# Moving weight roundings on ScalarE and VectorE, and the scaling of the first expert outputs, in a vision tower with a routed expert layer

### Which function is being tuned?

```python
# h: 16 images x 37 tokens x 192, after patch embedding and one attention layer
x = layernorm(h).reshape(-1, 192)                    # 592 tokens
probs = softmax(x @ router_w.T)
weights, sel = top_k(probs, 2)                       # 2 of 8 experts
# every token through its two experts, w1: 192x768, w2: 768x192, float32
ys = gelu(toks @ w1[e]) @ w2[e]
out[token] += ys * weight
h = h + out
```

### What does the change do?

Three roundings, of w2 of expert 3 and of w1 part 0 and w2 of expert 4, stand ahead of `take_high(1)` on ScalarE, and the later ones are dealt over the blocks in another way, on VectorE too. To allow another order of the parts, `w_high` and `w_split` become three semaphores each. For blocks 0 and 1 (`b < LATE_GATE`) the down product uses the three-product form of the last block, so that ScalarE has no `y_low` to take, and VectorE makes y with the gate in one operation. VectorE takes the gates in `combine` for all blocks; the scaling on GpSimd is gone. The gates of blocks 0 to 3 are made at block 1 and not 2. `turn_rows(4)` stands ahead of `down(2)`, and ScalarE and VectorE take that row ahead of their weight parts.

```diff
@@ GpSimd @@
                 if b < FIRST:
                     where = tag_rows[:, b, 0:1].bitcast(I32)
-                    pool.wait_ge(gate_ready, 1)
-                    nc.gpsimd.tensor_scalar(y[:, b, :], y[:, b, :], slot_gate[:, b:b + 1], None, ALU.mult).then_inc(y_scaled, 1)
-                    pool.wait_ge(y_scaled, b + 1)
@@ ScalarE @@
             def scale_low(b):
+                if b < LATE_GATE:
+                    return
                 act.wait_ge(down_done, b + 1)
-                if b < FIRST:
-                    nc.scalar.copy(y_low[:, b % 2, :], tokP[:, b % 2, D:2 * D]).then_inc(y_low_done, 1)
-                    return
-                act.wait_ge(gate_ready, b - FIRST + 2)
+                act.wait_ge(gate_ready, max(b - FIRST, -1) + 2)
                 nc.scalar.activation(y_low[:, b % 2, :], tokP[:, b % 2, D:2 * D], ACT.Copy, scale=slot_gate[:, b:b + 1]).then_inc(y_low_done, 1)
...
             take_high(0)
+            split_expert(3, (2,))
+            split_expert(4, (0,))
             gelu(0)
+            split_expert(4, (2,))
             take_high(1)
-            split_expert(3, (2,))
-            WEIGHTS = {0: ((4, 0), (4, 1)), 1: ((4, 2), (5, 0), (5, 1)), 2: ((5, 2), (6, 0)), 3: ((6, 1), (6, 2)), 4: ((6, 3),),
-                       5: ((7, 0), (7, 1)), 6: ((7, 2), (7, 3))}
+            WEIGHTS = {0: ((4, 1), (5, 0)), 1: ((5, 1), (5, 2)), 2: ((6, 0),), 3: ((6, 1), (6, 2)), 4: ((6, 3),),
+                       5: ((7, 0), (7, 1)), 6: ((7, 2),), 7: ((7, 3),)}
             for b in range(NB):
...
                 if b + 1 < NB:
                     gelu(b + 1)
+                if b + 2 == FIRST:
+                    take_row_high(FIRST)
                 for e, part in WEIGHTS.get(b, ()):
...
-                if b + 2 == FIRST:
-                    take_row_high(FIRST)
@@ TensorE @@
-                    if b == NB - 1:
+                    if b == NB - 1 or b < LATE_GATE:
...
+                if b + 2 == FIRST:
+                    turn_rows(FIRST)
                 down(b)
-                if b + 2 == FIRST:
-                    turn_rows(FIRST)
@@ VectorE @@
             def combine(b):
-                if b == NB - 1:
-                    dve.wait_ge(down_done, NB)
-                    dve.wait_ge(stored[b % 2], 16 * ((b - 4) // 2 + 1))
+                if b == NB - 1 or b < LATE_GATE:
+                    dve.wait_ge(down_done, b + 1)
+                    dve.wait_ge(gate_ready, 1)
+                    if b >= 4:
+                        dve.wait_ge(stored[b % 2], 16 * ((b - 4) // 2 + 1))
                     nc.vector.tensor_scalar(y[:, b % 4, :], tokP[:, b % 2, 0:D], slot_gate[:, b:b + 1], None, ALU.mult).then_inc(y_ready, 1)
                     return
...
-                nc.vector.scalar_tensor_tensor(out=y[:, b % 4, :], in0=tokP[:, b % 2, 0:D], scalar=slot_gate[:, b:b + 1] if b >= FIRST else 1.0,
+                nc.vector.scalar_tensor_tensor(out=y[:, b % 4, :], in0=tokP[:, b % 2, 0:D], scalar=slot_gate[:, b:b + 1],
                                                in1=y_low[:, b % 2, :], op0=ALU.mult, op1=ALU.add).then_inc(y_ready, 1)
...
-            WEIGHTS = {0: ((2, 2), (3, 0), (3, 1)), 1: ((3, 2), (4, 0), (4, 1)), 2: ((4, 2), (5, 0)), 3: ((5, 1), (5, 2), (6, 0)),
-                       4: ((6, 1), (6, 2)), 6: ((7, 0),), 7: ((7, 1),), 8: ((7, 2),)}
+            WEIGHTS = {0: ((2, 2), (3, 0), (3, 1)), 1: ((3, 2), (4, 0), (4, 1)), 2: ((4, 2),), 3: ((5, 0), (5, 1)), 4: ((5, 2),),
+                       5: ((6, 0), (6, 1)), 6: ((6, 2),), 7: ((7, 0),), 8: ((7, 1),), 9: ((7, 2),)}
             for b in range(NB):
                 hidden_low(b)
-                if b >= 1:
+                if b >= LATE_GATE:
                     combine(b - 1)
-                if b == 2:
-                    first_gates()
-                if b + 2 < NB and b + 2 > FIRST:
+                if b + 2 < NB and b + 2 >= FIRST:
                     take_row_rest(b + 2)
                 for e, part in WEIGHTS.get(b, ()):
                     low(e, part)
-                if b + 2 == FIRST:
-                    take_row_rest(FIRST)
+                if b == LATE_GATE - 1:
+                    first_gates()
+                    combine(0)
```

More of the change, by code:

```diff
@@ L77 @@
 SUM_ROWS = TP + 128
+LATE_GATE = 2
 SPREAD = NB - 3
@@ L255, in vit_tower @@
         prefix_ready = sem("prefix_ready")
-        w_high = sem("w_high")
-        w_split = sem("w_split")
+        w_high = [sem(f"w_high{part}") for part in range(3)]
+        w_split = [sem(f"w_split{part}") for part in range(3)]
         w_rows = sem("w_rows")
@@ L328, in vit_tower @@
         tags_landed = sem("tags_landed")
-        y_scaled = sem("y_scaled")
         gather_done = sem("gather_done")
@@ L555, in high @@
                 if part == 0:
-                    nc.scalar.copy(ew[:, e, W_H:W_L], w_raw[e][:, W_L:W_M]).then_inc(w_high, 1)
+                    nc.scalar.copy(ew[:, e, W_H:W_L], w_raw[e][:, W_L:W_M]).then_inc(w_high[0], 1)
                 elif part == 1:
                     if e > 1:
-                        act.wait_ge(w_split, 3 * e - 4)
-                    nc.scalar.copy(w_round[:, e % 2, :], w_raw[e][0:64, W_M:W_2]).then_inc(w_high, 1)
+                        act.wait_ge(w_split[1], e - 1)
+                    nc.scalar.copy(w_round[:, e % 2, :], w_raw[e][0:64, W_M:W_2]).then_inc(w_high[1], 1)
                 else:
-                    nc.scalar.copy(ew2[:, e, :, 0, :], w2_raw[e][:, :, 1, :]).then_inc(w_high, 1)
+                    nc.scalar.copy(ew2[:, e, :, 0, :], w2_raw[e][:, :, 1, :]).then_inc(w_high[2], 1)
             def proj_high_part(i):
@@ L1002, in low_or_high @@
             def low_or_high(b, j, part):
+                if b == 0:
+                    return ew2[:, 0, j, part, :]
                 return ew2[:, bass.ds(chosen[b], 1), j, part:part + 1, :].rearrange("p e k d -> p (e k d)")
@@ L1018, in up @@
                     e = NEEDED.index(b)
-                    pe.wait_ge(w_split, 3 * e + 2)
+                    pe.wait_ge(w_split[0], e + 1)
+                    pe.wait_ge(w_split[1], e + 1)
                     if e in (0, 1, 4, 5):
@@ L1043, in down @@
                 if b in NEEDED:
-                    pe.wait_ge(w_split, 3 * NEEDED.index(b) + 3)
+                    pe.wait_ge(w_split[2], NEEDED.index(b) + 1)
                 if b >= 2:
@@ L1102, in _ @@
                     choose(b + 2)
-                down(b)
                 if b + 2 == FIRST:
                     turn_rows(FIRST)
+                down(b)
             spread_out(NB - 2)
@@ L1201, in low @@
             def low(e, part):
-                dve.wait_ge(w_high, 3 * e + part + 1)
+                dve.wait_ge(w_high[part], e + 1)
                 if part == 0:
                     nc.vector.tensor_tensor(ew[:, e, W_L:W_M], w_raw[e][:, W_L:W_M], ew[:, e, W_H:W_L].bitcast(F32),
-                                            ALU.subtract).then_inc(w_split, 1)
+                                            ALU.subtract).then_inc(w_split[0], 1)
                 elif part == 1:
                     nc.vector.tensor_tensor(ew[0:64, e, W_M:W_2], w_raw[e][0:64, W_M:W_2], w_round[:, e % 2, :].bitcast(F32),
-                                            ALU.subtract).then_inc(w_split, 1)
+                                            ALU.subtract).then_inc(w_split[1], 1)
                 else:
                     nc.vector.tensor_tensor(ew2[:, e, :, 1, :], w2_raw[e][:, :, 1, :], ew2[:, e, :, 0, :].bitcast(F32),
-                                            ALU.subtract).then_inc(w_split, 1)
+                                            ALU.subtract).then_inc(w_split[2], 1)
             dve.wait_ge(pool_const, 6)
@@ L1427, in make_spread @@
                 if k == 0:
-                    dve.wait_ge(w_split, 3 * E)
+                    dve.wait_ge(w_split[1], E)
                 elif k == 2:
@@ L1450, in combine @@
             def combine(b):
-                if b == NB - 1:
-                    dve.wait_ge(down_done, NB)
-                    dve.wait_ge(stored[b % 2], 16 * ((b - 4) // 2 + 1))
+                if b == NB - 1 or b < LATE_GATE:
[3 more added lines that the diff above has]
+                        dve.wait_ge(stored[b % 2], 16 * ((b - 4) // 2 + 1))
                     nc.vector.tensor_scalar(y[:, b % 4, :], tokP[:, b % 2, 0:D], slot_gate[:, b:b + 1], None, ALU.mult).then_inc(y_ready, 1)
                     return
-                dve.wait_ge(y_low_done, b + 1)
+                dve.wait_ge(y_low_done, b + 1 - LATE_GATE)
                 if b >= 4:
                     dve.wait_ge(stored[b % 2], 16 * ((b - 4) // 2 + 1))
-                nc.vector.scalar_tensor_tensor(out=y[:, b % 4, :], in0=tokP[:, b % 2, 0:D], scalar=slot_gate[:, b:b + 1] if b >= FIRST else 1.0,
+                nc.vector.scalar_tensor_tensor(out=y[:, b % 4, :], in0=tokP[:, b % 2, 0:D], scalar=slot_gate[:, b:b + 1],
```

### What does the profiler show before the change?

The page is one execution under the profiler, slowest core; times in us unless marked ns, Lnnn a source line. Parts: engine busy times, 40 slices in busy tenths (PEclk is TensorE's granted clock), DMA queues, the critical chain, the costliest instruction groups (busy, mean ns, idle before and its releaser), DMA issues.

```text
span 166.8 us, 3599 instructions
## 1 busy us (share of the span) xinstructions
PE 156.8 (94%) x1237; PEld 148.3 (89%) x1237; DVE 120.7 (72%) x323; ACT 98.9 (59%) x206; POOL 73.3 (44%) x75
## 2 busy tenths in 40 slices
PE   7999999999999999997989879999999999999992
PEld 7887787899999998886979869899999999999982
DVE  1056687884676799899869999996598555558873
ACT  3061368997771236689386996877945555554500
POOL 8114117930000146116776869996143333336440
PEclk9999999999999999999999999999999999999999
DMA  5999998000000007999992442224323332226303
GB/s 179 302 393 387 380 431 284 3 4 2 2 4 0 4 0 252 380 375 376 378 371 80 90 120 28 24 24 51 72 25 52 49 50 24 28 24 143 118 4 109
DMA packets 16852, 23.43 MB, mean 140 GB/s; under 512 B 1739, under 2 KB 14107, under 8 KB 16803
## 3 DMA queue, kind: packets, MB, share of 16 engines
q1 hardware_dynamic: 14370, 20.87, 37.1%
q0 software_dynamic: 2464, 2.33, 9.8%
HBM read 20.41 MB, written 5.71 MB: 157 GB/s over the span
## 4 chain that ended last, share of the span: by engine, by line
PE 62%; DVE 23%; ACT 4%; DMA 4%; issue 3%; SPq 2%; POOL 1%; DVEq 0%; ACTq 0%
PE featP L1027 14%; PE tokP L1057 10%; PE turnP L810 5%; PE turnP L1037 5%; PE tokP L1059 4%; PE featP L857 4%; PE tokP L745 4%; PE featP L916 4%; DMA x_sb<-xT 4%; PE featP L836 3%; DVE hl L1448 2%; PE featP L971 2%; DVE ew L1211 2%; ACT ew L562 1%; PE tokP L768 1%
## 5 line engine op out<-in xcount | busy, mean ns | idle before, releaser
L1027 PE MATMUL featP<-ew,xs 128*128 (+1 forms) x170 | 34.0, 345 | 0.9 <-issue 0.9
L1057 PE MATMUL tokP<-ew,hh 128*128 (+1 forms) x96 | 28.6, 359 | 1.7 <-DVE hl L1448 1.5
L1027 PEld LDWEIGHTS featP<-ew,xs 128*128 128x128 f32 x170 | 29.0, 188 | 1.1 <-issue 1.1
L1448 DVE TENSOR_TENSOR hl<-turnP,hh 128x384 fp32r<-128x384 f32 x34 | 17.4, 551 | 15.7 <-ACT hh L658 15.6
L433 POOL TENSOR_TENSOR rstd<-ve,mhalf 128x1 f32<-128x1 f32 x15 | 9.0, 602 | 41.5 <-DVE ve L1128 41.5
L1059 PE MATMUL tokP<-ew,hl 128*128 (+1 forms) x96 | 24.1, 251 | 0.0
L650 ACT ACTIVATE act_full<-featP 128x768 f32<-128x768 f32 x17 | 13.8, 813 | 15.3 <-PE featP L1027 15.3
L1057 PEld LDWEIGHTS tokP<-ew,hh 128*128 128x128 f32 x96 | 18.0, 188 | 3.1 <-issue 3.1
L1059 PEld LDWEIGHTS tokP<-ew,hl 128*128 128x128 f32 x96 | 18.3, 191 | 0.0
L658 ACT CAST hh<-turnP 128x384 fp32r<-128x384 f32 x34 | 14.6, 482 | 0.0
L1037 PE MATMUL turnP<-ident,act_full 128*128 128x128 f32 x102 | 13.9, 272 | 0.0
(11 more groups left out here) (228 smaller groups left out, 384.2 us busy)
## 6 DMA issues: line engine op xcount, KB each, us to landing
w_raw<-expert_w SPq DMA_DIRECT2D x8, 768.0 KB, 10.7
w_raw<-expert_w SPq DMA_DIRECT2D x8, 576.0 KB, 11.3
slots<-empty_w SPq DMA_DIRECT2D x1, 1708.5 KB, 16.0
x_sb<-xT SPq DMA_DIRECT2D x4, 384.0 KB, 6.1
held_rows<-slots SPq DMA_DIRECT2D x13, 100.5 KB, 2.1
embed_sb<-embed_w SPq DMA_DIRECT2D x2, 288.0 KB, 3.1
even_sum<-empty_w SPq DMA_DIRECT2D x1, 576.0 KB, 14.0
odd_sum<-empty_w SPq DMA_DIRECT2D x1, 576.0 KB, 14.9
```

What stands on the lines that cost most here:

```text
L1027: mm = pe.matmul(featP[:, 1, half, 0:F // 2], xs[:, q % 2, g, c], up_cols(b, part + F // 2 * half), start=(k == 0), stop=(k == len(terms) ...
L1057: pe.matmul(tokP[:, b % 2, 0:2 * D], hh[:, c], down_cols(b, j, 2), start=(j == 0), stop=(j == FC - 1), skip_group_check=True)
L1448: nc.vector.tensor_tensor(hl[:, c], turnP[:, half, 0:F // 2], hh[:, c].bitcast(F32), ALU.subtract).then_inc(hid_low, 1)
```

### What were the times without the change?

| what | before |
|---|---|
| time, three runs | 170.25 us median (169.25 to 173.63) |
| the profiled execution, its own time | 168.58 us |
| its span | 166.8 us |
| granted TensorE clock, mean | 0.999 |
| busy: PE, DVE, ACT, POOL | 94%, 72%, 59%, 44% |
| chain that ended last, by engine | PE 62%, DVE 23%, ACT 4%, DMA 4% |
| start of the transposes of block 0, 1, 2, 3 | 83.81, 88.73, 92.82, 98.12 us |
| start of those of block 4, 5, 6, 7 | 103.55, 108.51, 113.17, 117.49 us |
| ScalarE rounding of w2 (line 562), spacing of parts 0 and 1 | 1.15 us, 0.74 us |
| VectorE remainder of w2 (line 1211), of part 0 (line 1205) | 1.35, 0.95 us |
| GpSimd scaling of y (line 497), mean of 4 | 2.32 us |
| down product, one of six steps, two-product form (lines 1057, 1059) | 0.29 us |
| the same, three-product form of the last block (lines 1054, 1055) | 0.33 us |

### What was predicted before the run?

From 82 to about 118 us TensorE was taken as nearly full, idling only where narrower engines hand over late. Gains of 0.7 + 0.87 + 0.7 less 0.6 and 0.2, about 1.5 us, gave 168.6 us, range 166.7 to 170.3.

### Did it help?

The kernel needs nearly the same time, 0.4% less.

The changed kernel takes 169.13 us (median of 20 runs, 168.14 to 170.14) against 169.77 us of the kernel before on the same chips (median of 20, 168.94 to 173.63). The ratio is 0.996, with a 95% interval from 0.9943 to 0.9976: 0.64 us faster. One traced execution among the experiments had a granted clock of 0.980 and a span of 170.9 us (0.83 in its first 20 us, 1.00 after them), and it is read only from its block 0 on.

A forecast was written before the change was run, and what follows sets the result against it.

The forecast's parts named there:

- Down(0) sooner: Block 0's down product: roundings moved into ScalarE's pauses let the hidden half be rounded about 1.0 us sooner; 0.7 us gained.
- The three-product form of down(0) and down(1): Down products of blocks 0 and 1: 0.33 us a step against 0.29, 0.6 us lost over twelve steps and first matmuls.
- The new wait behind the tags: VectorE ahead of block 2's hidden half: waits for tags landing 2.3 us after issue, then gates and y; 0.2 us lost.
- The early row 4: Ahead of block 4's up product: taking row 4 ahead of weight remainders removes TensorE's idle time of 0.87 us.
- The spread of the later weight parts: Blocks 4 to 8: some 0.7 us gained, estimated from block periods of 4.6 to 4.9 us against 4.32.
- GpSimd's scaling: GpSimd's scalings of y, 2.3 us: claimed to be off the path, so that removing them brings nothing.

### Why was the prediction right in its range and half wrong in its sum?

The prediction was 168.6 us, about 1.5 us less than before; measured were 169.13 against 169.77, a gain of 0.64 us (0.41 to 0.97 by the interval of the ratio). The time lies in the range, and "within 2%" came true. The size of the gain was put at more than double. Counted from block 0's transposes to those of block 16, the traces show 0.95 us.

Up(b) and down(b) are here the two expert products of block b on TensorE, row 4 is the rows of block 4, turned and taken ahead of the weight parts in the changed kernel, and starts are those of a block's transposes, counted from block 0's in one trace each.

**Main cause of the measured gain.** In blocks 2 to 5 TensorE is held by VectorE's ordered list of hidden values, rows and weight remainders, and three moves together let it get through sooner: the earlier row 4, the roundings on ScalarE and the new dealing of the remainders. Row 4's 0.87 us wait ahead of up(4) is the largest piece: the changed kernel leads by 0.05 us at block 3 and by 1.19 at block 4. None is enough without the others. With the early row 4 put back alone the kernel took 169.81 us against 169.68 for the kernel before (ratio 1.0006). With ScalarE's roundings and their dealing put back alone it took 169.60 against 170.17 (0.9986), and with VectorE's dealing put back alone 169.41 against 169.68 (0.9981); the interval of each of these ratios contains 1. For the last two it also overlaps that of the changed kernel (0.9943 to 0.9976), so the loss is read from the starts of block 16: 72.43 us before, 71.48 after, and 72.60, 72.54 and 72.10 with each of the three put back. The losses, 1.12, 1.06 and 0.62 us, add to far more than the 0.95 us of the whole, as pieces of one chain do.

**Step by step.**

- Down(0) sooner, as roundings fill ScalarE's pauses: 0.7 us forecast, 0.73 measured (2.40 us behind the transposes against 3.13). The hidden half was rounded 1.19 us sooner, where 1.0 was forecast.
- The three-product form of down(0) and down(1): 0.6 us of loss forecast. From the first product to the next transposes it took 1.99 us in both blocks, against 1.79 and 1.68: 0.5 us in all.
- The new wait behind the tags: the hidden half of block 2 was forecast 0.2 us later than before, and came 0.21 us later (11.67 us from block 0 against 11.46), with VectorE idle for 1.25 us ahead of the tags and down(2) waiting 0.61. The landing 2.1 us after issue was as taken.
- These three sizes were right, but they don't add. Down(2) starts where the tags let it, 0.19 us later than before (12.49 against 12.30), whatever TensorE won or lost ahead of it. The forecast counted this 0.2 us and the 0.7 and 0.6 as well, and didn't list the 0.73 us that down(2) already waited in the kernel before. That 0.7 - 0.6 is near nothing is luck, and the slip cost the sum only 0.1 us. What the roundings bring at the end they bring through VectorE and through block 7: with ScalarE's order put back up(5) came 0.74 us later and block 7 took 4.65 us and not 4.32. One VectorE remainder began during GpSimd's casts there and took 1.57 us and not 0.94, and the operation behind it 0.80 and not 0.27; how much of the 0.74 us is theirs no run separates.
- The early row 4: 0.87 us forecast. The wait ahead of up(4) vanished, and the lead grew by 1.14 us. Right, a little low.
- The spread of the later weight parts: 0.7 us forecast for blocks 4 to 8. **This is the step that failed.** The lead went from 1.19 us at block 4 to 0.95 at block 8, a loss of 0.24. The term was taken from block periods of 4.6 to 4.9 us against 4.32, and it counted only what would close. Blocks 5 and 7 did fall from 4.65 and 4.63 us to 4.32 (the forecast had read block 7 as one of 4.32 already). But block 4 went from 4.80 to 5.11 us, as up(5) waited 0.55 us for expert 5's remainder, and block 6 from 4.33 to 4.90, as up(7) waited 0.31 us for expert 6's. The remainders had not been set beside the blocks that need them. The wait of up(7) is the new dealing's own: it puts the remainders of expert 6 into block 5 although block 7 needs them. That of up(5) isn't: with the old dealing it starts at 20.12 us all the same, against 20.14, behind as much work of VectorE. Measured by undoing it alone the dealing on VectorE is worth 0.62 us, near the forecast, but as a share of a gain that row 4 and the roundings also need and not as a term on top of theirs.

The sum of the other four steps, 0.7 + 0.87 - 0.6 - 0.2, is 0.8 us, near the 0.95 of the traces, in part by the luck just named. What the fifth should have brought is in part in reach: with part 0 of expert 6 moved from block 5 to block 4 and nothing else, the kernel took 168.56 us against 169.81 (ratio 0.9898), and block 16 started 0.50 us sooner. This shows that up(7)'s wait gave gain back.

**GpSimd's scaling.** That it was off the path was right: with the whole old path of y put back (two-product form, copies on ScalarE, scaling on GpSimd, gates at block 2) the kernel took 168.40 us against 169.68, and was no slower than the changed kernel. The new path costs time up to block 3, in the longer form and by the place of the tags: with the old one put back alone the kernel led the changed one by 0.75 us at block 3, and by 0.01 at block 16. Whether it costs anything at the end is not shown. With part 0 of expert 6 moved as well, block 16 started 0.47 us sooner than with that move alone (70.51 against 70.98), but two traces of the same code differ by 0.33 us at up(5), and the two times, 168.33 and 168.56 us, have nearly the same interval of the ratio (0.9856 to 0.9938 and 0.9856 to 0.9941).

The Trainium skill, "Perfetto Trace Analysis", section "Optimization Strategy", advises to find the gaps on the most contended engine and to determine which semaphore each waits for. The traces agree that this finds the place, and add a caution: the row ahead of up(5) named a copy on ScalarE in one kernel, where the end of VectorE's remainder, 0.35 us ahead of the start as in three others, showed the true one; the copy was of a row that this product doesn't use.

### What carries over to other kernels?

When work is dealt anew over the steps of an engine that works in order, write beside each piece the step that needs it, and put it into a real pause at least one step ahead. A forecast of such a move has to list the waits that it opens beside those that it closes, and what is won or lost ahead of a wait for a transfer is not added to that wait. Moving 0.87 us of work by one block was worth 0.50 us, half as much as the whole change. An engine with such a list swallows gains made before it and can also pass them on, so follow the lead over the kernel before block by block, from a common start, and look where it shrinks. And before a wait for a far transfer is placed in such a list, look at what stands behind it.

### What did the runs show of the hardware?

The VectorE remainder of 64x768 values took 0.94 us when it had begun before GpSimd's casts, as in after (93.72 against 93.83), and 1.57 us when it began during them, as in the kernel before and with ScalarE's order put back. With ScalarE's order put back the small gate operation, 0.18 us in the kernel before, took 0.80 us. These VectorE operations read two tensors from SBUF. The Trainium skill, "SBUF — State Buffer", section "SBUF: two separate sides", says that a VectorE operation with two SBUF inputs and a GpSimd operation that reads SBUF exclude each other, and that whichever starts first keeps the shared ports to its end. These durations on VectorE agree with that. In the kernel before, another remainder began at 92.65, behind the first record of GpSimd's casts (92.43), and took its usual 0.94 us; it followed the one ahead of it on VectorE without a gap, and the casts took 3.35 us there against 2.31 in after, so GpSimd may itself have been waiting. No run here takes GpSimd's casts away to prove it.

The six steps of the two-product form took 1.68 us when down followed up without a gap, and 1.79 us behind a wait, where the first product took 0.41 us and not 0.33.
